# Layer 2's eight images written out, with the next image's queries placed between the last MLP tiles

## The chip, the cores and the metric

The kernel runs on one core of a Trainium2 chip. The metric is the device time of one execution in microseconds (us). The core has five engines that run hand-written programs side by side and wait for each other by semaphores: TensorE (PE: matmuls; its weight loads are listed as PEld), VectorE (DVE), ScalarE (ACT), GpSimd (POOL) and SyncE (SP), which issues the DMAs.

## The reference

The input x is 8 images of 32 x 32 pixels and 512 channels, 1024 tokens each. Layer 1 (group norm, self-attention with 8 heads, output projection, residual) is not touched. Layer 2 computes for each image:

```
x_ln   = layernorm(x)                                  # 1024 x 512
q      = x_ln @ wq + bq                                # queries
o      = gelu(depthwise_conv7x7_stride2(q))            # 16 x 16 x 512
interp = bilinear samples of x at 256 places, offset by tanh(o @ pw_w)
k = v  = interp @ wv + bv
attn   = softmax(heads(q @ mq) heads(k @ mk)^T)        # 8 heads, 1024 x 256
z      = (attn heads(v @ mv)) @ mo_w + mo_b + x
out    = gelu(layernorm(z) @ mlp_w + mlp_b) + z
```

## The kernel before

All of layer 2's matmuls split fp32 operands in a high and a low part and run three products (`three`, L825, its matmul is L830), so a tile of 128 x 512 that contracts 512 channels costs twelve matmuls: four chunks k of three. Tokens go in eight tiles t = 0 to 7 of 128 (half 0 is tiles 0 to 3, half 1 is tiles 4 to 7), channels in four tiles c.

One image passes these stages. **Normalisation of x** per token tile: centre (L812) and scale (L817) on VectorE, the high part (L820) on ScalarE, the low part (L823) on VectorE, from statistics L1529 and L1531. **Query projection** (`project`, L833): eight groups (half s, channel tile c) of twelve matmuls; VectorE evicts them into the padded image qpad (L1419), which GpSimd has zeroed (L1556). **Convolution**: 115 operations on VectorE (L1408) and 82 taps on TensorE (L1099), whose diagonal weights ScalarE makes (L1257). **Offsets, samples, keys and values.** **Attention** in 16 units of a head and half the tokens: scores (L1190, L1191), maxima, exponentials (L1334), scaling by GpSimd (L1562), transposes (L1200), low parts (L1492), output, and its low part al (L1475). **MLP stages**: in stage t TensorE does mo for tile t, then the transposes of zn (L1233) for tile t-1, then the mlp product for tile t-2. VectorE does z = mo + residual (L1510), statistics (L1512 to L1514), zl of tile t-1 (L1518), zn (L1524) once GpSimd has raised the variance to -1/2 (L1575), and ot of tile t-2 (L1551); ScalarE does zh (L1353) and the gelu (L1362), GpSimd the residual additions (L1567, four of them ahead of stage 0, the others one per stage), and the last addition (L1589). Stages 3 to 7 also normalise tiles 0 to 3 of the next image. SyncE stores each tile.

Seven images run in a loop (L1593) whose body is one image followed by a barrier over all engines that clears the semaphores (L1595); the eighth is written out behind it. Every image sits in a block of its own, and at a block's end all engines meet too. With EARLY = 2, two of the eight projection groups, (0, 0) and (0, 1), stand at the end of the image before, behind its last MLP tile; (0, 2) and (0, 3) stand at the start of the image, and while TensorE does these, VectorE normalises tiles 4 to 7. A prologue does the same for the first image.

I write pj0 to pj3 for the four projection groups of half 0, ml0 to ml7 for the mlp products, and z(t), zn(t) and so on for tile t.

## Time and profile before

| | us |
|---|---|
| median of three runs | 4412.85 (4411.47 to 4413.67) |
| the profiled execution | 4408.6 |
| its span in the trace | 4406.9 |
| layer 1 and prologue, to the first half-1 projection | 2546.0 |
| layer 2 from there, eight images | 1860.9 |
| TensorE busy over the span | 4119.7 (93%) |
| VectorE, ScalarE, GpSimd busy | 3071.6 (70%), 2523.8 (57%), 1313.1 (30%) |

The profile's times come from the one profiled execution. "Busy" counts instructions in execution; the granted clock (PEclk) is 1.00 at 2.4 GHz and 0.50 at 1.2 GHz. Idle time of an engine is given in brackets before the instruction that ends it, with what released it; "issue" stands for no releaser that the profile shows, "PEq" for TensorE's sequencer.

### The profile page before, as it was taken

To read this page: it belongs to the slowest core of one execution; us is meant where nothing else is said; L and a number is where in the kernel's file an instruction comes from. 1 tells how busy PE (TensorE), PEld (TensorE's weight loads), DVE (VectorE), ACT (ScalarE), POOL (GpSimd) and SP (SyncE) were. 2 spreads that over 40 slices of the span, in tenths; PEclk is the share of its full clock that TensorE was granted. 3 is DMA by queue.
4 is the path that set the end of the run, shared out by engine and by line. 5 is a ranking of instruction groups with operands and counts; after the bars stand their busy time and mean duration, and the time that the engine had idled before them with its cause. 6 is when DMAs were issued, how large, how long until landed. Compare 5 with 4: busy or idle time off the path is not lost. (4 is left out here: it accounts for less than half of the span.)

```text
span 4406.9 us, 65281 instructions
## 1 busy us (share of the span) xinstructions
PE 4119.7 (93%) x22762; PEld 3415.9 (78%) x22762; DVE 3071.6 (70%) x5125; ACT 2523.8 (57%) x5486; POOL 1313.1 (30%) x1423
## 2 busy tenths in 40 slices
PE   7999989989999999899999899999999898989998
PEld 6977978978878879789788577777777776767777
DVE  3983965947839839659478368677686867676867
ACT  3864845837828638558377146464646363645545
POOL 1432423422324314234234004041323223140404
PEclk9999999999999999999999899999999999999999
DMA  2221221221212212212211302030303121212212
GB/s 79 49 66 32 55 64 28 58 59 29 68 39 46 66 35 49 70 28 58 58 39 39 118 23 84 26 86 15 96 20 78 39 58 58 58 58 48 68 33 64
DMA packets 113184, 236.20 MB, mean 54 GB/s; under 512 B 17260, under 2 KB 33704, under 8 KB 112808
## 3 DMA queue, kind: packets, MB, share of 16 engines
q1 hardware_dynamic: 112808, 231.41, 19.6%
q8 instruction: 209, 3.42, 0.3%
q14 instruction: 167, 1.37, 0.1%
HBM read 80.35 MB, written 33.55 MB: 26 GB/s over the span
## 5 line engine op out<-in xcount | busy, mean ns | idle before, releaser
L560 DVE TENSOR_REDUCE a_neg_max<-a_ps 128x1 f32<-128x1024 f32 x512 | 626.2, 1224 | 396.3 <-PE a_ps L443 396.3
L577 DVE TENSOR_TENSOR a_pl<-a_ps,a_ph 128x512 fp32r<-128x512 f32 x1024 | 655.0, 680 | 11.6 <-ACT a_ph L519 8.3
L519 ACT ACTIVATE a_ph<-a_ps 128x512 fp32r<-128x512 f32 x1024 | 555.1, 593 | 188.2 <-PE a_ps L454 185.1
L526 ACT ACTIVATE a_prob<-a_ps,a_neg_max 128x1024 f32<-128x1024 f32 x512 | 572.7, 1118 | 20.5 <-DVE a_neg_max L560 20.5
L1562 POOL TENSOR_SCALAR b_prob<-b_prob,b_row_inv 128x256 f32<-128x256 f32 x512 | 247.6, 484 | 1049.2 <-DVE b_row_inv L1480 1013.3
L427 PE MATMUL a_ps<-a_ph,a_v 128*128 128x256 f32 x2048 | 550.7, 302 | 0.0
L640 POOL TENSOR_TENSOR a_qk<-a_fold_s,a_fold_r 64x256 f32<-64x256 f32 x256 | 188.4, 736 | 1213.1 <-DVE a_fold_s L568 1213.1
L454 PE MATMUL a_ps<-a_ident,a_prob 128*128 128x128 f32 x4096 | 534.4, 273 | 10.0 <-DVE a_pl L577 10.0
L454 PEld LDWEIGHTS a_ps<-a_ident,a_prob 128*128 128x128 f32 x4096 | 474.9, 140 | 86.9 <-issue 19.3
L427 PE MATMUL a_ps<-a_pl,a_v 128*128 128x256 f32 x2048 | 509.3, 282 | 0.0
L442 PE MATMUL a_ps<-a_kh,a_qs 128*128 128x512 f32 x1024 | 410.4, 401 | 31.2 <-ACT a_prob L526 13.0
L443 PE MATMUL a_ps<-a_kl,a_qs 128*128 128x512 f32 x1024 | 404.8, 395 | 0.0
L427 PEld LDWEIGHTS a_ps<-a_pl,a_v 128*128 128x128 f32 x2048 | 389.8, 190 | 0.0
L427 PEld LDWEIGHTS a_ps<-a_ph,a_v 128*128 128x128 f32 x2048 | 386.6, 189 | 0.0
L1408 DVE SCALAR_TENSOR_TENSOR b_acc<-b_qpad,b_dww,b_acc 128x256 f32<-128x256 f32 x880 | 363.9, 488 | 4.9
L1257 ACT ACTIVATE b_diag<-b_ident,b_dww 128x128 f32<-128x128 f32 x656 | 250.7, 399 | 145.9 <-PE b_ps L1099 92.9
L1099 PE MATMUL b_ps<-b_qpad,b_diag 128*128 128x256 f32 x1312 | 324.1, 408 | 0.0
L1099 PEld LDWEIGHTS b_ps<-b_qpad,b_diag 128*128 128x128 f32 x1312 | 249.4, 190 | 72.9
L251 PE MATMUL a_ps<-a_xh,wqkv_hi 128*128 128x512 f32 x512 | 212.3, 415 | 57.4 <-issue 30.9
L442 PEld LDWEIGHTS a_ps<-a_kh,a_qs 128*128 128x128 f32 x1024 | 194.0, 189 | 69.6 <-POOL a_kl L631 21.7
L1334 ACT ACTIVATE b_prob<-b_ps,b_neg_max 128x256 f32<-128x256 f32 x512 | 236.1, 479 | 18.0 <-DVE b_neg_max L1485 18.0
L555 DVE TENSOR_TENSOR a_v<-a_ps,a_v 128x512 fp32r<-128x512 f32 x64 | 44.3, 692 | 285.9 <-ACT a_v L491 285.9
(246 smaller groups left out, 9340.7 us busy)
## 6 DMA issues: line engine op xcount, KB each, us to landing
a_qs<-a_qk SPq DMA_DIRECT2D x128, 256.0 KB, 4.3
a_kl<-a_qk SPq DMA_DIRECT2D x128, 256.0 KB, 4.4
a_xtok<-in_x SPq DMA_DIRECT2D x64, 256.0 KB, 4.4
a_tok<-in_x SPq DMA_DIRECT2D x64, 256.0 KB, 4.4
x<-a_tok SPq DMA_DIRECT2D x64, 256.0 KB, 2.0
b_xs<-x SPq DMA_DIRECT2D x64, 256.0 KB, 4.9
b_qs<-b_qh SPq DMA_DIRECT2D x64, 256.0 KB, 3.0
b_qs<-b_ql SPq DMA_DIRECT2D x64, 256.0 KB, 3.8
```

The costliest lines, as they stand in the source:

```text
L427: mm = pe.matmul(ps[:, 6 + b % 2, 0:256], v[:, kt, h * P:(h + 1) * P], q_[:, b % 2, kt, :], start=kt == 0 and e == 0, stop=kt == TT - 1 an ...
L442: pe.matmul(bank, q_, kh[:, j, n], start=True, stop=False)
L443: mm = pe.matmul(bank, q_, kl[:, j, n], start=False, stop=True)
L454: mm = pe.transpose(ps[:, 4 + n % 2, kk * P:(kk + 1) * P], prob[:, u % 2, kt * P:(kt + 1) * P], ident[:])
L519: act.activation(ph[:, b % 2, 4 * g:4 * g + 4, (u % 2) * P:(u % 2 + 1) * P], ps[:, 4 + n % 2, :].rearrange("p (k q) -> p k q", k=4), ACT.C ...
L526: act.activation(prob[:, i_ % 2, :], ps[:, 2 * (i_ % 2):2 * (i_ % 2) + 2, :] .rearrange("p a b -> p (a b)"), ACT.Exp, bias=neg_max[:, i_:i ...
L560: dve.tensor_reduce(neg_max[:, i_:i_ + 1], ps[:, 2 * (i_ % 2):2 * (i_ % 2) + 2, :] .rearrange("p a b -> p (a b)"), AX, ALU.max, negate=Tru ...
L577: dve.tensor_tensor(pl[here], ps[:, 4 + n % 2, :].rearrange("p (k q) -> p k q", k=4), raw(ph[here]), ALU.subtract).then_inc(pl_ok, 1)
L1099: mm = pe.matmul(ps[:, c, 0:NS], diag[:, e % DIAGS, :], src, start=first, stop=last)
L1257: act.activation(diag[:, e % DIAGS, :], ident[:], ACT.Copy, scale=dww[:, c, n:n + 1])\
L1408: dve.scalar_tensor_tensor(dst, src, dww[:, c, n:n + 1], dst, ALU.mult, ALU.add)\
L1562: pool.tensor_scalar(prob[:, u % 2, t, :], prob[:, u % 2, t, :], row_inv[:, c:c + 1], 0.0, ALU.mult, ALU.add).then_inc(sc_ok, 1)
```

## The change

What it does:

1. **No loop.** `image(r)` is written out eight times, the barrier that cleared semaphores between images is gone, and the semaphores count on: `at(sem, n)` adds what r images have counted. Each image keeps its own block. SyncE waits for its stores only in the last image.
2. **Queries.** All four groups of half 0 stand in the previous image: pj0 between mo(7) and the transposes of tile 6, pj1 behind ml5, pj2 behind ml6, pj3 behind ml7. The prologue does four instead of two. The image starts with half 1.
3. **Tiles 4 to 7 of the next image are normalised** at the end of the previous one: tile 4 in stage 8, tile 5 in stage 9, and 6 and 7 behind the last stage (in the prologue behind the bias evictions). They reuse memory of z, so each waits for the last addition of its tile.
4. **MLP stages further apart.** The transposes take tile t-2, mlp tile t-3 (before: 1 and 2), in eleven stages instead of ten. mo uses three PSUM banks; the first three chunks of mo(0) and mo(1), 18 matmuls, stand inside the attention's last units.
5. **Values behind scores.** The first half of values(0), scores(0), the rest of values(0), values(1), scores(1), where values(0), scores(0), values(1), scores(1) stood.
6. GpSimd does six residual additions ahead of stage 0 instead of four, and zeroes the next image's qpad in stages 8, 9 and behind. PSUM banks of the queries, keys and values are renumbered to fit, and ScalarE's first diagonals wait for the mlp tiles and stores.

```diff
 
             n = slice(c * P, (c + 1) * P)
-            return three(pe, ps[:, 4 * s + c, :], (xh[s][:, k, n], xl[s][:, k, n]),
+            return three(pe, ps[:, Q_BANK[4 * s + c], :], (xh[s][:, k, n], xl[s][:, k, n]),
                          (wh["wq"][:, k, :], wl["wq"][:, k, :]), k == 0, k == CT - 1)
 
-        EARLY = 2
-
+        def prepared(dve, t, n):
+
+            centre(dve, t).then_inc(ln1, 1)
+            dve.wait_ge(ln1, n)
+            scale(dve, t).then_inc(ln_ok, 1)
 
         with nc.Block() as block:
...
-                for c in range(EARLY):
+                for c in range(CT):
                     for k in range(CT):
-                        project(pe, 0, c, k)
+                        mm = project(pe, 0, c, k)
+                    mm.then_inc(q_ps, 1)
 
                 pe.wait_ge(lo_ok, 12)
...
-        nc.all_engine_barrier(sems_to_clear=range(min(nums), max(nums) + 1))
+                dve.tensor_tensor(bmo[:], ps[:, 2, :], bo_raw[:], ALU.add).then_inc(chn, 1)
+                dve.tensor_tensor(bmlp[:], ps[:, 3, :], bm_raw[:], ALU.add).then_inc(chn, 1)
+                dve.wait_ge(rstd_ok, 2)
+                for t in range(4, TT):
+                    prepared(dve, t, t + 1)
+                for t in range(4, TT):
+                    dve.wait_ge(xh_ok, t + 1)
+                    low(dve, t).then_inc(xl_ok, 1)
+
+        nc.all_engine_barrier()
...
-        K_BANK = (6, 0, 1, 2)
-        V_BANK = (7, 6)
-
-
-        STATS_AT = {0: (0,), 1: (1, 2), 2: (3, 4), 7: (5,), 8: (6, 7)}
-        POWER_AT = (2, 9)
+        K_BANK = (6, 3, 7, 2)
+        V_BANK = (6, 7)
+        MO_BANK = (0, 1, 6)
+
+
+        STATS_AT = {0: (0,), 1: (1, 2), 2: (3, 4), 7: (5, 6), 8: (7,)}
+        POWER_AT = (2, 8)
...
+        def image(r):
+
+            more = r + 1 < n_images
+
+            def at(sem, n):
+
+                return r * EACH[sem.num] + n
...
-                    for s in range(2):
-                        for c in range(EARLY if s == 0 else 0, CT):
-                            for k in range(CT):
-                                if s == 1 and c == 0:
-                                    pe.wait_ge(xh_ok, k + 1)
-                                    pe.wait_ge(xl_ok, k + 1)
-                                mm = project(pe, s, c, k)
-                            mm.then_inc(q_ps, 1)
+                    def projection(s, c):
+
+                        for k in range(CT):
+                            if c == 0:
+                                pe.wait_ge(xh_ok, at(xh_ok, 8 * (1 - s) + 4 * s + k + 1))
+                                pe.wait_ge(xl_ok, at(xl_ok, 8 * (1 - s) + 4 * s + k + 1))
+                            mm = project(pe, s, c, k)
+                        mm.then_inc(q_ps, 1)
+
+                    for c in range(CT):
+                        if r > 0 and c < 2:
+                            pe.wait_ge(y_ok, at(y_ok, c - 1))
+                        projection(1, c)
...
+                    def mixed(t, chunks):
+
+                        if t >= 3:
+                            pe.wait_ge(z1_ok, at(z1_ok, t - 2))
+                        n = slice(t * P, (t + 1) * P)
+                        for k in chunks:
+                            if t in (0, TT // 2) or k == 0:
+                                done = 2 * GR * (k + 1) - (1 if t < TT // 2 else 0)
+                                pe.wait_ge(ah_ok, at(ah_ok, done))
+                                pe.wait_ge(al_ok, at(al_ok, done))
+                            mm = three(pe, ps[:, MO_BANK[t % 3], :], (qh[:, k, n], ql[:, k, n]),
+                                       (wh["mo"][:, k, :], wl["mo"][:, k, :]), k == 0, k == CT - 1)
+                        if CT - 1 in chunks:
+                            mm.then_inc(mo_ps, 1)
+
+                    values(0, 0)
+                    scores(0)
+                    values(0, 1)
+                    values(1, 0)
+                    values(1, 1)
+                    scores(1)
+                    for n in range(2, U + 4):
                         if n < U:
                             scores(n)
-                        if n == 0:
-                            values(1)
                         if n >= 4:
                             output(n - 4)
-                        if 2 <= n < U + 2:
+                        if n == U + 1:
+                            mixed(0, range(CT - 1))
+                        if n == U + 2:
+                            mixed(1, range(CT - 1))
+                        if n < U + 2:
                             transposes(n - 2)
 
-
-                    for t in range(TT + 2):
+                    for t in range(TT + 3):
                         if t < TT:
-                            if t >= 2:
-                                pe.wait_ge(z1_ok, t - 1)
-                            n = slice(t * P, (t + 1) * P)
-                            for k in range(CT):
-                                if t == 0:
-                                    pe.wait_ge(ah_ok, 2 * GR * (k + 1))
-                                    pe.wait_ge(al_ok, 2 * GR * (k + 1))
-                                mm = three(pe, ps[:, t % 2, :], (qh[:, k, n], ql[:, k, n]),
-                                           (wh["mo"][:, k, :], wl["mo"][:, k, :]), k == 0, k == CT - 1)
-                            mm.then_inc(mo_ps, 1)
-                        if 1 <= t <= TT:
-                            u = t - 1
-                            pe.wait_ge(zn_ok, u + 1)
+                            mixed(t, (CT - 1,) if t < 2 else range(CT))
+                        if more and t == TT:
+                            pe.wait_ge(z1_ok, at(z1_ok, TT - 1))
+                            projection(0, 0)
+                        if 2 <= t < TT + 2:
+                            u = t - 2
+                            pe.wait_ge(zn_ok, at(zn_ok, u + 1))
                             if u >= 2:
-                                pe.wait_ge(zl_ok, u - 1)
+                                pe.wait_ge(zl_ok, at(zl_ok, u - 1))
                             for k in range(CT):
                                 mm = pe.transpose(ps[:, 2 + u % 2, k * P:(k + 1) * P], zn[:, u % 2, k * P:(k + 1) * P],
                                                   ident[:])
                             mm.then_inc(zt_ps, 1)
-                        if t >= 2:
-                            u = t - 2
-                            pe.wait_ge(zl_ok, u + 1)
+                        if t >= 3:
+                            u = t - 3
+                            pe.wait_ge(zl_ok, at(zl_ok, u + 1))
                             if u >= 2:
-                                pe.wait_ge(y_ok, u - 1)
+                                pe.wait_ge(y_ok, at(y_ok, u - 1))
                             for k in range(CT):
                                 mm = three(pe, ps[:, 4 + u % 2, :], (zh[:, u % 2, k, :], zl[:, u % 2, k, :]),
                                            (wh["mlp"][:, k, :], wl["mlp"][:, k, :]), k == 0, k == CT - 1)
                             mm.then_inc(ml_ps, 1)
-                    if after is not None:
-                        pe.wait_ge(z1_ok, TT)
-                        pe.wait_ge(xh_ok, 8)
-                        pe.wait_ge(xl_ok, 8)
-                        for c in range(EARLY):
-                            for k in range(CT):
-                                project(pe, 0, c, k)
+                        if more and t >= TT:
+                            if t == TT:
+                                pe.wait_ge(z1_ok, at(z1_ok, TT))
...
+                    def next_low(w):
+
+                        dve.wait_ge(xh_ok, at(xh_ok, 8 + w + 1))
+                        low(dve, w).then_inc(xl_ok, 1)
+
+                    def next_ln(w):
+
+                        dve.wait_ge(rstd_ok, at(rstd_ok, 2 + w // 4 + 1))
+                        if w >= 4:
+                            dve.wait_ge(out_ok, at(out_ok, w + 1))
+                        prepared(dve, w, at(ln1, 8 + w + 1))
...
+                                next_ln(w)
+                        if t >= 3:
+                            u = t - 3
+                            dve.wait_ge(ml_ps, at(ml_ps, u + 1))
+                            if u >= 2 or r > 0:
+                                dve.wait_ge(o_st[u % 2], at(o_st[u % 2], 16 * (u // 2)))
                             dve.tensor_tensor(ot[:, u % 2, :], ps[:, 4 + u % 2, :], bmlp[:], ALU.add).then_inc(y_ok, 1)
+                        if more and t == TT:
+                            next_ln(4)
+                        if more and t == TT + 1:
+                            next_low(4)
+                            next_ln(5)
+                    if more:
+                        next_low(5)
+                        next_ln(6)
+                        next_low(6)
+                        next_ln(7)
+                        next_low(7)
...
-                    for t in range(4):
+                        pool.wait_ge(z_ok, at(z_ok, t + 1))
+
+                    for t in range(6):
                         residual(t)
...
+                            if t + 6 < TT:
+                                residual(t + 6)
...
-        if n_images > 1:
-            with nc.Fori(0, n_images - 1) as i:
-                image(i, x2[1:])
-                nc.all_engine_barrier(sems_to_clear=range(min(nums), max(nums) + 1))
-        image(n_images - 1)
+                            pool.wait_ge(out_ok, at(out_ok, u + 1))
+                        if more and t in (TT, TT + 1):
+                            if t == TT:
+                                pool.wait_ge(mo_ps, at(mo_ps, TT))
+                            pad(t - TT, CT + t - TT + 1)
+                    if more:
+                        for c in (2, 3):
+                            pad(c, CT + c + 1)
+
+        for r in range(n_images):
+            image(r)
```

**VectorE, end of an image and start of the next, before** (b_ot is the MLP's output tile; b_ln, b_xh and b_xl are the normalised tile with its high and low part):

```order
L1551 TENSOR_TENSOR b_ot<-b_ps,b_bmlp 128x512 [waits b_o_st0,b_ml_ps]
L1551 TENSOR_TENSOR b_ot<-b_ps,b_bmlp 128x512 [waits b_o_st1,b_ml_ps]
L1031 UNCONDITIONAL_BRANCH
L1593 REGISTER_ALU [waits barrier_Pool_Activation_PE_DVE_SP_release]
L1593 COMPARE_AND_BRANCH
L1364 UNCONDITIONAL_BRANCH
L812 SCALAR_TENSOR_TENSOR b_ln_8423<-b_xs,b_mv,b_lng 128x512 x4
L817 SCALAR_TENSOR_TENSOR b_ln_8423<-b_ln_8423,b_rstd,b_lnb 128x512 [waits b_ln1] x4
L823 TENSOR_TENSOR b_xl_8424<-b_ln_8423,b_xh_8422 128x512 [waits b_xh_ok] x4
L1419 TENSOR_TENSOR b_qpad<-b_ps,b_bqw 128x16x32 [waits b_pad_ok] x2
```

and after:

```order
L1616 TENSOR_TENSOR b_ot<-b_ps,b_bmlp 128x512 [waits b_o_st1,b_ml_ps]
L823 TENSOR_TENSOR b_xl_8424<-b_ln_8423,b_xh_8422 128x512 [waits b_xh_ok]
L812 SCALAR_TENSOR_TENSOR b_ln_8423<-b_xs,b_mv,b_lng 128x512 [waits b_out_ok,b_rstd_ok]
L817 SCALAR_TENSOR_TENSOR b_ln_8423<-b_ln_8423,b_rstd,b_lnb 128x512 [waits b_ln1]
L823 TENSOR_TENSOR b_xl_8424<-b_ln_8423,b_xh_8422 128x512 [waits b_xh_ok]
L812 SCALAR_TENSOR_TENSOR b_ln_8423<-b_xs,b_mv,b_lng 128x512 [waits b_out_ok,b_rstd_ok]
L817 SCALAR_TENSOR_TENSOR b_ln_8423<-b_ln_8423,b_rstd,b_lnb 128x512 [waits b_ln1]
L823 TENSOR_TENSOR b_xl_8424<-b_ln_8423,b_xh_8422 128x512 [waits b_xh_ok]
L1068 UNCONDITIONAL_BRANCH
L1434 UNCONDITIONAL_BRANCH [waits barrier_Pool_Activation_PE_DVE_SP_release]
L1476 TENSOR_TENSOR b_qpad<-b_ps,b_bqw 128x16x32 [waits b_q_ps,b_pad_ok] x5
```

The normalisation of half 1, which stood behind the boundary four tiles at a time, now stands ahead of it, tile by tile, behind the last ot.

**TensorE at the boundary, before** (b_wq is the projection's weight):

```order
L830 MATMUL b_ps<-b_wq_hi,b_xl_8421 128x512
L1031 UNCONDITIONAL_BRANCH
L1593 REGISTER_ALU [waits barrier_Pool_Activation_PE_DVE_SP_release]
L1593 COMPARE_AND_BRANCH
L1079 UNCONDITIONAL_BRANCH
L830 MATMUL b_ps<-b_wq_hi,b_xh_8419 128x512
```

and after:

```order
L830 MATMUL b_ps<-b_wq_hi,b_xl_8421 128x512
L1068 UNCONDITIONAL_BRANCH
L1117 UNCONDITIONAL_BRANCH [waits barrier_Pool_Activation_PE_DVE_SP_release]
L830 MATMUL b_ps<-b_wq_hi,b_xh_8422 128x512 [waits b_xl_ok,b_xh_ok,b_y_ok]
```

The projection on the boundary's far side read half 0 without a wait and now reads half 1 and waits for its high and low parts; the compare-and-branch of the loop is gone, a wait for the barrier's release is still there.

**TensorE between MLP tiles 5 and 6, before** (b_zn is transposed by b_ident):

```order
L830 MATMUL b_ps<-b_mlp_lo,b_zh 128x512
L830 MATMUL b_ps<-b_mlp_hi,b_zl 128x512
L1233 MATMUL b_ps<-b_ident,b_zn 128x128 [waits b_zl_ok,b_zn_ok]
L1233 MATMUL b_ps<-b_ident,b_zn 128x128 x3
L830 MATMUL b_ps<-b_mlp_hi,b_zh 128x512 [waits b_y_ok,b_zl_ok]
L830 MATMUL b_ps<-b_mlp_lo,b_zh 128x512
```

and after, between pj0 and ml5:

```order
L830 MATMUL b_ps<-b_wq_hi,b_xh_8419 128x512 [waits b_xl_ok,b_xh_ok]
L830 MATMUL b_ps<-b_wq_lo,b_xh_8419 128x512
L830 MATMUL b_ps<-b_wq_hi,b_xl_8421 128x512
L1298 MATMUL b_ps<-b_ident,b_zn 128x128 [waits b_zl_ok,b_zn_ok]
L1298 MATMUL b_ps<-b_ident,b_zn 128x128 x3
L830 MATMUL b_ps<-b_mlp_hi,b_zh 128x512 [waits b_y_ok,b_zl_ok]
```

The transposes (L1233 before, L1298 after) now stand behind pj0's last chunk, which has a wait of its own for the fourth tile of half 0.

## Rows read from the trace of the kernel before

**Rows 1.** TensorE's windows by image: us, then busy time (instructions) per engine, PEclk, DMA share, GB/s.

```profile
2546.02:2780.94 234.92, 219.62 (x1053) 172.76 (x1053) 171.68 (x326) 122.28 (x321) 63.26 (x94) 0.99 0.20 55
...
3251.39:3487.10 235.71, 218.66 (x1053) 171.85 (x1053) 172.76 (x328) 122.84 (x321) 63.28 (x94) 0.99 0.20 54
...
3957.77:4189.22 231.45, 218.37 (x1054) 171.58 (x1052) 171.63 (x326) 120.86 (x318) 63.28 (x94) 0.99 0.20 55
...
2780.94:2942.68 161.74, 156.79 (x782) 122.70 (x781) 118.56 (x229) 101.42 (x278) 34.89 (x68) 1.00 0.21 50
2942.68:3016.36 73.68, 62.84 (x274) 50.09 (x272) 53.64 (x98) 21.28 (x43) 28.33 (x27) 0.95 0.18 65
```

**Rows 2.** TensorE's waits over seven images: total us, how many, longest us.

```profile
PE b_ps L1233 <- DVE b_zn L1524: 39.1, 28, 2.3
PE b_ps L830 <- issue: 31.6, 6, 6.0
PE b_ps L1200 <- POOL b_prob L1562: 24.1, 21, 1.4
```

**Rows 3.** Timeline of one image boundary: start us, duration us, engine, line, operation, count [idle before].

```profile
3008.01 2.74 DVE L812 SCALAR_TENSOR_TENSOR b_ln<-b_xs,b_mv,b_lng 128x512 f32<-128x512 f32 x4 [8.80 <-issue]
...
3009.23 0.79 PE L830 MATMUL b_ps<-b_wq_hi,b_xh 128*128 128x512 f32 x1 [5.25 <-issue]
...
3014.05 2.18 ACT L820 ACTIVATE b_xh<-b_ln 128x512 fp32r<-128x512 f32 x4
```

**Rows 4.** Windows of about 3.4 us with the granted clock of each.

```profile
2992.08:2995.49 3.41, 3.41 (x10) 2.62 (x9) 2.19 (x5) 1.11 (x2) 1.29 (x1) 0.50 0.00 0
3009.20:3012.50 3.30, 3.27 (x8) 2.60 (x9) 3.30 (x6) 3.29 (x12) 1.53 (x2) 0.50 0.02 7
3012.60:3016.00 3.40, 3.40 (x16) 2.79 (x16) 2.10 (x5) 3.40 (x10) 0.00 (x0) 1.00 0.00 0
```

**Rows 5.** Timeline of attention end and first MLP stages, TensorE, VectorE and GpSimd.

```profile
2938.45 1.09 PE L1200 MATMUL b_ps<-b_ident,b_prob 128*128 128x128 f32 x8 [0.73 <-POOL b_prob L1562]
...
2943.51 0.69 DVE L1475 TENSOR_TENSOR b_ql<-b_ps,b_qh 64x512 fp32r<-64x512 f32 x1 [1.20 <-ACT b_qh L1317]
...
2945.64 0.69 DVE L1510 TENSOR_TENSOR b_z<-b_ps,b_z 128x512 f32<-128x512 f32 x1 [1.44 <-PE b_ps L830]
...
2948.20 1.59 DVE L1524 TENSOR_SCALAR b_zn<-b_z,b_zmv,b_zrs 128x512 f32<-128x512 f32 x1 [0.73 <-POOL b_zrs L1575]
...
2948.24 1.26 POOL L1567 TENSOR_TENSOR b_z<-b_z,b_bmo 128x512 f32<-128x512 f32 x1
...
2950.52 0.67 DVE L1510 TENSOR_TENSOR b_z<-b_ps,b_z 128x512 f32<-128x512 f32 x1
...
2956.18 0.67 DVE L1510 TENSOR_TENSOR b_z<-b_ps,b_z 128x512 f32<-128x512 f32 x1
...
2958.79 1.55 DVE L1524 TENSOR_SCALAR b_zn<-b_z,b_zmv,b_zrs 128x512 f32<-128x512 f32 x1 [0.20 <-POOL b_zrs L1575]
```

**Rows 6.** Timeline of one steady MLP stage on VectorE.

```profile
2975.14 0.68 DVE L1510 TENSOR_TENSOR b_z<-b_ps,b_z 128x512 f32<-128x512 f32 x1
...
2978.07 0.55 DVE L1524 TENSOR_SCALAR b_zn<-b_z,b_zmv,b_zrs 128x512 f32<-128x512 f32 x1 [0.52 <-POOL b_zrs L1575]
...
2978.54 0.69 DVE L823 TENSOR_TENSOR b_xl<-b_ln,b_xh 128x512 fp32r<-128x512 f32 x1
...
2979.14 0.75 DVE L812 SCALAR_TENSOR_TENSOR b_ln<-b_xs,b_mv,b_lng 128x512 f32<-128x512 f32 x1
...
2980.59 0.68 DVE L1551 TENSOR_TENSOR b_ot<-b_ps,b_bmlp 128x512 f32<-128x512 f32 x1
...
2981.19 0.68 DVE L1510 TENSOR_TENSOR b_z<-b_ps,b_z 128x512 f32<-128x512 f32 x1
```

**Rows 7.** Timeline of the restart behind the prologue, VectorE and TensorE.

```profile
2538.58 2.74 DVE L812 SCALAR_TENSOR_TENSOR b_ln<-b_xs,b_mv,b_lng 128x512 f32<-128x512 f32 x4 [1.21 <-PEq L1017]
...
2538.64 0.77 PE L830 MATMUL b_ps<-b_wq_hi,b_xh 128*128 128x512 f32 x1 [2.60 <-PEq L1017]
```

336 lines of the change are left out of this document (174 added, 162 removed).

## The prediction

> **What bounds the kernel now.** I read the windows by image first [rows 1]. Layer 2 is eight near-equal periods: each runs from the start of the half-1 query projection of one image to the same point of the next, 234.92 to 235.71 us for the six that pass the loop's end and 231.45 for the seventh, which leaves the loop (sum of the seven: 4189.22 - 2546.02 = 1643.2, mean 234.74). TensorE is busy some 219 of each. One period splits in 161.74 from that start to the first mo matmul, with the engine 97% busy, and 73.68 of mo, MLP and image boundary, where it is busy 62.84. The change touches the second piece above all.
>
> Then the list of TensorE's waits over the seven periods [rows 2]: 39.1 us for zn, 31.6 for "issue" (six times, 5.2 on average: the loop's end), 24.1 for the scaled probabilities. So some 5.6 us of waits for zn, 5 of boundary and 3.4 at the attention's ends stand in a period.
>
> The boundary [rows 3] shows which engine restarts late: all stop, TensorE comes back after 5.25 us idle, VectorE after 8.80, and VectorE then normalises tiles 4 to 7 (2.74 for the four centre operations, as long again for scale, then the high parts on ScalarE) while TensorE projects. Around it the granted clock falls to half, 0.50 (1.2 GHz of the 2.4): 8 matmuls in 3.30 us where the next 3.40 hold 16 [rows 4], so each such stretch of about 3.4 us costs 1.7. A second one, 10 matmuls in 3.41, follows the wait of 2.3 for zn(7) in this image [rows 2, 4].
>
> Last, VectorE in the MLP stages [rows 5, 6]: stages 4 to 7 repeat every 6.05 us with only 0.52 idle. TensorE's own work for one stage is 24 matmuls and four transposes, 5.8 to 5.95. VectorE is already as full as TensorE there: whatever is moved onto it is not hidden.
>
> **The change, part by part.** Call A' the end of the last attention output.
>
> *Start of the image to A'.* Eighteen mo matmuls come before A' instead of behind it: 18 x 0.23 (sixteen in 3.40 us are fifteen intervals of 0.23 [rows 4]) = +4.15. They fill the wait of 0.73 for scaled probabilities at the attention's end [rows 5] and most of a shorter one behind it: -0.95 (bounds -0.7 and -2). Values behind scores moves the same matmuls round; the wait for the first probabilities is ended by VectorE's and GpSimd's chain from scores(1), ahead of which the same matmuls stand, so I give it -0.2 (bounds 0 and -2.7: of the three waits for probabilities per image, 24.1 us in 21 times, two stand there [rows 2]). 161.74 + 4.15 - 0.95 - 0.2 = 164.75.
>
> *A' to the last low part of tiles 0 to 3: VectorE's chain.* z(0) comes at A' + 1.45, behind the last al, which starts 0.83 after the output and takes 0.69 [rows 5]. Stage 0 takes 4.88 and stage 1 5.66, as now [rows 5]: zn is 1.59 beside GpSimd's residual addition and 0.55 without it [rows 6], and residuals 6 and 7 still stand beside zn(0) and zn(1). Stages 2 and 3 lose that (1.55 - 0.55 each): z to zn 2.61 [rows 5], zn to the next 0.47, two statistics with their variance 1.8 (in stage 1 two take 1.6: zn(1) to z(2) is 3.12, zn(0) to z(1), with one, 2.32) give 4.9 for stage 2; 2.6 + 0.47 + 1.45 (centre and scale) + 0.60 (ot) = 5.1 for stage 3. Stages 4 to 6 are 6.04 each as now [rows 6]. Stage 7 is z to zn 2.93, 0.47, two statistics 1.6 and low 0.60: 5.66 with its hop. In all 1.45 + 4.88 + 5.66 + 4.9 + 5.1 + 18.1 + 5.66 = 45.75. TensorE has less to do in these stages and waits at four places: 1.5 and 1.7 for zn(0), zn(1), 3.5 for the first zl (stages now lag 2 and 3, so the first MLP tile starts later with nothing put ahead of it) and 2 to 2.6 at the last chunk of pj0 for low(3). Of the waits for zn the change thus removes only 2.28 for zn(7), and puts in two new ones.
>
> *From there TensorE leads.* 0.70 (rest of pj0) + 0.36 + 2.8 + 2.8 + 0.36 + 2.8 + 2.8 + 2.8 (transposes, MLP 5, pj1, transposes, MLP 6, pj2, MLP 7; twelve matmuls are 2.8) = 15.4: MLP 7 ends at 61.15.
>
> *The tail behind MLP 7* is what the change adds. The order of VectorE shows it: ot(7) 0.60, low(5) 0.60, centre and scale 1.54, high(6) on ScalarE 0.70 with its hop, low(6) 0.60, centre and scale 1.54, high 0.70, low(7) 0.68 = 7.0 [rows 3, 6]. The only cover is pj3, 2.8. Then one barrier, since each image keeps its block: the prologue's end shows VectorE idle 1.21 for two [rows 7], so 0.6 for one. 61.15 + 7.0 + 0.6 = 68.7. TensorE is idle 4.7 us at the boundary, against 5.2 now: the loop's cost goes, and the moved normalisation takes its place. Before, groups (0, 2) and (0, 3) at the image's start cover part of this normalisation and (0, 0) and (0, 1) the MLP's last tile; now three of the four are spent earlier, between the MLP tiles.
>
> *Clock and port.* One stretch at half clock behind that idle time, +1.7 (bounds 0 and 3.4 [rows 4]). GpSimd's last addition may stand beside low(5), centre(6), scale(6), which read two SBUF operands. The nearest row is zn beside the residual addition, 1.0 longer for an addition of 1.26 [rows 5, 6]; the bounds are 0 and 1.3, and I take half, 0.6.
> The Trainium skill (SBUF — State Buffer, section on the two separate sides) says that a VectorE operation with two SBUF inputs and a GpSimd one that reads SBUF hold a shared port exclusively, one blocking the other whole. The trace agrees for zn, 1.59 beside the residual addition and 0.55 without. By the rule the tail would cost 1.3 instead of half of it, seven times 0.7, and the sum would be 4434.
>
> *Period:* 164.75 + 68.7 + 1.7 + 0.6 = 235.75, against the mean 234.74: +1.0, seven times +7.
>
> *Prologue.* Two more projections, 2 x 2.8 = +5.6, which were at the first image's start as cover. Behind the last bias matmul the same chain runs (evictions, centre, scale, high, low): now 2546.02 - (2538.64 - 2.60) = 9.98 [rows 1, 7]; then 1.3 + 4 x 1.45 + 2.5 + 0.8 of barrier = 10.4. With a stretch at half clock (1.5) +7.5. Bounds +5.5 and +11.
>
> *Last image.* No next image, so no cover is wanted: A shifts by +3.0 as above; VectorE's stages are the same less the ones that lose the port conflict (-2); one more stage of lag puts +0.3: +1.3.
>
> Semaphores counting on, the last stores not awaited (TensorE's queries behind MLP 7 covered their landing), the table load gone from ScalarE (it stood beside VectorE's centre operations) and the pads moved into GpSimd's idle time cost or give nothing: ScalarE and GpSimd are idle for half a period and more, and without that cover a pad would be late by some 1.3 us.
>
> Sum: 7 + 7.5 + 1.3 = +15.8. Against the profiled run's own 4408.6 (its span 4406.9 and 1.7 around it) that is 4424.4; the median of the runs, 4412.85, lies 4.25 above that run, and a difference carries over: **about 4429**.
>
> **Rivals.**
> (a) *Faster: the loop's end was the price.* The seventh period has the same work and no jump back, and is 4 us shorter [rows 1]. If each boundary becomes like it, 6 x -3.9 = -23, and with the prologue's +7.5 it ends at about 4397. For it: the six are alike and TensorE is released by nothing but "issue". Against it: the order puts 7.0 us of VectorE chain behind MLP 7 with 2.8 of cover. It decides at the point where that chain fits into pj3.
> The Trainium skill (Runtime: NRT & Kernel Launch, section Instruction fetch mechanics) says that a taken branch to code outside the window forces a fetch, and prefers unrolling; the trace agrees in that loop-backs idle 5.2 and the loop's exit 2.1 [rows 2].
> (b) *Same: the boundary's half clock goes*, since the idle time there is split in waits for one tile after the other. Without the 1.7 the period is 234.05, seven times -0.7, in all +4: about 4417. For it: the half clock follows the long idle time; against it: 4.7 is hardly less than 5.2.
> (c) *Slower, by more: two falls of the clock.* The new wait at pj0 (2 to 2.6 us) and the one at the first MLP tile (3.5) are as long as the wait of 2.3 for zn(7) behind which the clock fell now [rows 4]: +1.7 to +3.4 more in each image, seven times, about 4445. Against it: part of this fall's 1.7 is in the old period too. It decides whether the clock falls behind both.
> (d) *The change doesn't do what it says:* the barrier is not gone. The order shows each engine's block still ending in a wait for the release; this is in the sum already. If it cost as much as the loop's (5 us in addition to the chain), the total would be +45; I hold that for unlikely, since no jump back stands there.
>
> **How the numbers follow.** My forecast 0.42; (c) 0.12 and (d) with its own price 0.04, all slower; (b) 0.25, within 0.2%; (a) 0.17, faster. A measurement of this kernel can tell about 0.2% from no change, here 8.8 us: 4404 to 4421.7. Of the forecast's own mass (4418 to 4438) a tenth lies below 4421.7. So faster 0.17, same 0.29, slower 0.54. The range of 8 in 10 reaches from 4399, where (a)'s upper part begins, over (b) to 4447, which takes in the middle of (c).
>
> **What the changed profile would show.** TensorE idle 4 to 5.5 us at each image boundary, ended by xl (VectorE, low part), no longer by "issue"; the chain ot(7), low, centre, scale, low behind MLP 7 of about 7 us; waits of about 3.5 for the first zl and 2 for low(3); zn at 1.59 only in stages 0 and 1; periods near 235.7, all seven alike; the first half-1 projection about 7.5 later than now. It is wrong if the boundary idles under 3 us, or if the MLP stages take other than 6.0.

## The result

The changed kernel takes 4440.2 us (median of 4 runs, 4431.25 to 4441.43), the kernel before 4412.16 (4408.43 to 4413.67). The ratio is 1.006 with a 95% interval of 1.0043 to 1.0078: slower by 28 us. The profiled execution of the changed kernel took 4431.25, its span is 4429.5; it is the fastest of the four, and its span is 22.6 above that of before (4406.9).

The 22.6 lie in three places. The first half-1 projection starts at 2549.18 instead of 2546.02 (+3.2). From there the seven periods sum to 4210.31 - 2549.18 = 1661.1 instead of 1643.2 (+17.9, so 2.6 each), and the last image takes 219.2 instead of 217.7 (+1.5).

The seven periods as one window each, before and changed (us, then busy time of PE, PEld, DVE, ACT, POOL, PEclk, DMA share, GB/s):

```profile
2546.02:4189.22 1643.20, 1533.83 (x7365) 1205.57 (x7365) 1201.95 (x2278) 854.33 (x2234) 442.84 (x658) 0.99 0.20 55
2549.18:4210.31 1661.13, 1542.77 (x7365) 1218.91 (x7365) 1207.82 (x2276) 840.28 (x2221) 450.48 (x662) 0.97 0.20 54
```

TensorE runs the same 7365 matmuls in both. It is idle for 118.4 us instead of 109.4 and busy for 1542.8 instead of 1533.8: half of the 17.9 is waiting, the other half is matmuls that ran at the lower granted clock.

The windows by image of the changed kernel, with one image split at the end of the attention output, answer to [rows 1]. Columns: stretch, us, busy time (instructions) of PE, PEld, DVE, ACT, POOL, PEclk, DMA share, GB/s.

```profile
2786.03:3022.77 236.74, 219.42 (x1053) 173.13 (x1053) 172.36 (x326) 119.79 (x318) 63.65 (x94) 0.98 0.20 54
3022.77:3263.05 240.28, 223.90 (x1053) 177.63 (x1053) 172.82 (x326) 119.97 (x318) 63.65 (x94) 0.95 0.19 53
3735.69:3971.51 235.82, 218.96 (x1053) 173.06 (x1053) 172.32 (x326) 119.79 (x318) 63.62 (x94) 0.98 0.20 54
2786.03:2952.77 166.74, 162.34 (x798) 127.52 (x799) 117.23 (x226) 103.97 (x291) 37.18 (x70) 0.99 0.21 51
2952.77:3022.77 70.00, 57.08 (x256) 45.60 (x254) 55.13 (x100) 15.81 (x27) 26.47 (x25) 0.97 0.18 61
```

A plain period is 235.8 to 236.9. The one of 240.28 has the mean clock 0.95, the other two listed have 0.98. An image's first piece is 166.74 (161.74 before: five more, of which 4.1 are the moved mo matmuls), its second 70.00 (73.68 before).

TensorE's waits over seven images (total us, how many, longest) answer to [rows 2]:

```profile
PE b_ps L830 <- PEq L1068: 39.4, 7, 5.6
PE b_ps L830 <- DVE b_zl L1587: 22.9, 7, 3.3
PE b_ps L1298 <- DVE b_zn L1593: 20.3, 14, 1.5
...
PE b_ps L1236 <- ACT b_prob L1396: 10.1, 7, 1.4
PE b_ps L1249 <- POOL b_prob L1643: 9.5, 7, 1.4
...
PE b_ps L830 <- DVE b_xl L823: 5.9, 7, 1.1
```

The wait of 31.6 for "issue" is now one of 39.4 at the block's branch (5.6 in each image, L1068). The waits for zn fell from 39.1 to 20.3 (L1298 is the old L1233), but 22.9 for the first zl and 5.9 for low parts are new.

What stands behind the 5.6 is seen in the timeline of VectorE, GpSimd and TensorE at a boundary, which answers to [rows 3]:

```profile
3014.42 0.69 DVE L1616 TENSOR_TENSOR b_ot<-b_ps,b_bmlp 128x512 f32<-128x512 f32 x1 [1.83 <-PE b_ps L830]
3015.03 0.68 DVE L823 TENSOR_TENSOR b_xl<-b_ln,b_xh 128x512 fp32r<-128x512 f32 x1
...
3016.41 1.66 DVE L817 SCALAR_TENSOR_TENSOR b_ln<-b_ln,b_rstd,b_lnb 128x512 f32<-128x512 f32 x1
3018.76 0.69 DVE L823 TENSOR_TENSOR b_xl<-b_ln,b_xh 128x512 fp32r<-128x512 f32 x1 [0.69 <-ACT b_xh L820]
...
3021.60 0.69 DVE L823 TENSOR_TENSOR b_xl<-b_ln,b_xh 128x512 fp32r<-128x512 f32 x1 [0.69 <-ACT b_xh L820]
```

```profile
3015.92 1.59 POOL L1670 TENSOR_TENSOR b_ot<-b_ot,b_z 128x512 f32<-128x512 f32 x1 [2.51 <-ACT b_ot L1428]
```

```profile
3022.77 0.77 PE L830 MATMUL b_ps<-b_wq_hi,b_xh 128*128 128x512 f32 x1 [5.63 <-PEq L1068]
```

The last MLP tile is there at 3014.4, and ot(7), the low parts of tiles 5, 6 and 7 with the centre and scale of 6 and 7 end at 3021.60 + 0.69 = 3022.29, 7.87 later. pj3 covers 2.7 of it; TensorE stands still for 5.63 and starts 0.48 behind VectorE's last operation. The scale operation beside GpSimd's last addition takes 1.66 instead of 0.75.

The granted clock of three stretches answers to [rows 4]:

```profile
2967.24:2970.65 3.41, 3.32 (x8) 2.64 (x9) 3.07 (x9) 0.00 (x0) 1.15 (x2) 0.50 0.00 0
3022.80:3026.20 3.40, 3.40 (x8) 2.72 (x9) 2.37 (x4) 3.40 (x13) 0.00 (x0) 0.50 0.00 0
3134.49:3141.32 6.83, 5.84 (x22) 5.35 (x23) 4.74 (x8) 4.66 (x18) 3.70 (x8) 0.50 0.57 128
```

The clock is at 0.50 behind the wait for the first zl, behind the boundary, and, in one image of this execution, at the start of the attention for 6.83 us. Added up from the trace's clock levels, the eight periods of layer 2 spend 46 us at half clock before and 88 after. From 2540 us of each trace on, which takes in the end of the prologue, it is 50 and 96 (the measure of the table below), and ahead of 2540, where the two kernels do nearly the same, 173 and 160.

Of the four runs of the changed kernel the profiled one has a mean granted clock of 0.971, the other three 0.968 to 0.969. A difference of 0.002 to 0.003 of 4440 us is 9 to 13 us at most, and these three runs are 8.4 to 10.2 us longer: an estimate that lays the whole difference between the runs to the clock.

### The profile page after: what moved, and what is told of

It is laid out like the page before. It is cut to its first block and busy times, and to the rows that moved or that the text cites. A ratio compares the mean times of both kernels' runs of the same rounds, so it can differ in the third digit from the quotient of the medians.

```text
span 4429.5 us, 64969 instructions
## 1 busy us (share of the span) xinstructions
PE 4124.4 (93%) x22762; PEld 3427.2 (77%) x22762; DVE 3076.7 (69%) x5125; ACT 2507.8 (57%) x5473; POOL 1314.4 (30%) x1423
## 5 line engine op out<-in xcount | busy, mean ns | idle before, releaser
L577 DVE TENSOR_TENSOR a_pl<-a_ps,a_ph 128x512 fp32r<-128x512 f32 x1024 | 654.7, 680 | 11.6 <-ACT a_ph L519 8.3
```

The lines of the kernel that those rows point to most:

```text
L577: dve.tensor_tensor(pl[here], ps[:, 4 + n % 2, :].rearrange("p (k q) -> p k q", k=4), raw(ph[here]), ALU.subtract).then_inc(pl_ok, 1)
```

## Experiments

The written-out loop alone, one block, the old order of values and scores 1 in the changed kernel ran on one chip; mo back, the two with queries last, and scores 1 in the written-out kernel on a second; old distances and the two combinations on a third, each time with the kernel before beside them. Ratios are to the kernel before, with 95% intervals. Differences from the changed kernel are differences of medians between chips, on which the kernel before had 4409.1 to 4412.5, so 3 us of them can be the chip's. Medians in us:

| kernel | median | ratio | at half clock from 2540 us on, profiled run |
|---|---|---|---|
| before | 4409 to 4413 | 1 | 50 |
| changed | 4440.2 | 1.006 (1.0043 to 1.0078) | 96 |
| before, loop written out | 4379.3 | 0.9927 (0.9913 to 0.994) | 18 |
| ... and scores 1 ahead of values 1 | 4375.9 | 0.9922 (0.9909 to 0.9935) | 12 |
| changed, one block | 4421.8 | 1.0026 (1.0016 to 1.0036) | 106 |
| changed, old order of values | 4446.3 | 1.0078 (1.0064 to 1.0091) | 167 |
| changed, scores 1 ahead of values 1 | 4423.5 | 1.0032 (1.0021 to 1.0042) | 113 |
| changed, mo back | 4428.3 | 1.0037 (1.0024 to 1.005) | 123 |
| changed, queries last | 4407.0 | 0.9986 (0.9978 to 0.9995) | 58 |
| changed, one block and queries last | 4401.5 | 0.9977 (0.9968 to 0.9985) | 82 |
| changed, old stage distances | 4425.7 | 1.003 (1.0018 to 1.0041) | 110 |
| changed, one block, queries last, scores 1, old distances | 4371.6 | 0.9904 (0.9889 to 0.9919) | 61 |
| the same with mo back | 4356.3 | 0.9871 (0.9856 to 0.9886) | 26 |

My theory was that VectorE's chain sets the boundary and the stages. The rivals: the loop's jump was the price of the boundary, and the rest of the change is harmless; or the barrier is the price.

### The loop written out, nothing else

```diff
-            with nc.Fori(0, n_images - 1) as i:
+            for i in range(n_images - 1):
                 image(i, x2[1:])
                 nc.all_engine_barrier(sems_to_clear=range(min(nums), max(nums) + 1))
```

> The kernel before with its seven-image loop written out and nothing else changed: the barrier that clears the semaphores stays between images. My theory of the boundary says that the jump back is the difference between the six periods of 235.4 us and the seventh of 231.45, so all periods come to about 231.5 and the kernel is 20 to 24 us faster than before (ratio 0.9947). The rival, that the barrier with its clearing makes the 5.2 us of idle time whatever the jump, expects periods of 235 and no change.

Measured: 0.9927, which is 32 us of the 4412 (30 by the medians side by side, 4379.3 against 4409.1), so more than the 24. TensorE's waits over seven images and two periods:

```profile
PE b_ps L1233 <- DVE b_zn L1524: 39.0, 28, 2.3
...
PE b_ps L830 <- PEq L1595: 11.6, 7, 2.2
...
PE b_ps L830 <- DVE b_xl L823: 3.0, 7, 0.4
```

```profile
3008.26:3238.57 230.31, 218.31 (x1053) 171.66 (x1053) 171.45 (x326) 119.35 (x318) 63.00 (x94) 0.99 0.20 56
3238.57:3469.16 230.59, 217.03 (x1053) 170.41 (x1053) 171.46 (x326) 119.38 (x318) 63.02 (x94) 1.00 0.20 55
```

The boundary's idle time is 11.6 / 7 = 1.7 instead of 5.2, with both barriers still there. So the jump back cost 3.6 of the 5.2 [rows 2]. The trace also shows what happens at the jump: at each of the loop's six passes three packets of the instruction queues, two of 8 KB and one of 16, start 2.4 to 3.3 us ahead of TensorE's first matmul, inside its idle time. At the loop's exit and at the seven boundaries here these three are absent, and the whole run has 197 and 156 packets on the two instruction queues against 209 and 167. The periods are 230.0 to 231.2: 0.3 to 1.4 less than the one at the old loop's exit [rows 1]. The rest of the gain is the clock. Before, some 6.8 us at half clock stand around each of the loop's six boundaries [rows 4]; here one stretch of 3.41 stands in every second image, one of the four at the first boundary and three behind zn(7). Over the seven periods TensorE is idle 89.2 us instead of 109.4 and busy 1524.6 instead of 1533.8: of the 29.5 us that they are shorter, 20 are idle time and 9 the clock. The first rival was right on the loop and understated it. What it had wrong is that the rest is harmless: the change has this gain in it and still ends 28 us above, so its other parts cost about 60.

### The changed kernel in one block

```diff
-            with nc.Block() as block:
-                @block.tensor
+                @parts["tensor"].append          # and so for each engine
...
+        with nc.Block() as block:
+            for name, programs in parts.items():
+                def whole(engine, programs=programs):
+                    for program in programs:
+                        program(engine)
+                getattr(block, name)(whole)
```

> The changed kernel with all eight images of layer 2 in one block, so that no barrier and no branch stands between images; every engine's instructions and order stay. If VectorE's chain behind the last MLP tile sets the boundary, the wait of TensorE stays, only 0.5 of barrier goes and the chunks for tiles 4 to 6 may run ahead of tile 7 (9 matmuls, 2.1 us): the boundary's idle time falls from 5.6 to about 3, and the kernel is 15 to 22 us faster than the changed one (about 4415 to 4422). If the barrier alone set it, idle time goes to under 1 and it is 35 us faster. If the barrier costs nothing, no change.

Measured: 4421.8, 18 us less than the changed kernel, inside what my theory expected. The wait did not go, it changed its name:

```profile
PE b_ps L830 <- DVE b_xl L823: 26.1, 21, 1.9
```

26.1 us in 21 waits, three in each image (3.7 us together), for low parts: one at pj0 (0.5) and two at the start of half 1 (1.1 and 1.9), so 3.0 at the boundary. The barrier is worth 0.5 and the chunks that run ahead of it 2; VectorE's chain is the rest.

### Queries behind the last MLP tile

```diff
-                        if more and t >= TT:
-                            if t == TT:
-                                pe.wait_ge(z1_ok, at(z1_ok, TT))
-                            projection(0, 1 + t - TT)
+                    if more:
+                        pe.wait_ge(z1_ok, at(z1_ok, TT))
+                        for c in range(1, CT):
+                            projection(0, c)
```

> The changed kernel with pj1, pj2 and pj3 behind the last MLP tile instead of one behind each of ml5, ml6 and ml7. My theory says that VectorE's chain of 7.9 us behind the last MLP tile had 2.8 of cover; now it has 8.4, and the last MLP tile ends up to 5.6 earlier. Expected: boundary idle time of TensorE from 5.6 to 0.5 to 1.5 with its clock fall gone or rarer, about 1 us of new waits between the MLP tiles, each image 4 to 6 us shorter, 28 to 42 us in all (about 4400 to 4412). Rival: the same wait only moves between the MLP tiles (zl of tiles 6 and 7 late), no change.

> Both edits together: one block and pj1 to pj3 behind the last MLP tile. Expected: no idle time of TensorE at the boundary at all, since nothing but the tiles' low parts is waited for; 2 to 4 us per image less than one block alone (4421.8), about 4390 to 4405. Rival: the barrier hides nothing once the cover is right, the same time as with the queries last alone.

Measured: 4407.0, 33 us less than the changed kernel, and 4401.5 with one block, both inside what was expected. TensorE's waits with the queries last, in blocks:

```profile
PE b_ps L830 <- DVE b_zl L1587: 34.2, 14, 3.3
...
PE b_ps L830 <- DVE b_xl L823: 6.0, 7, 1.3
PE b_ps L830 <- PEq L1068: 5.4, 7, 1.1
```

The boundary's idle time fell from 5.6 to 5.4 / 7 = 0.8, the waits for zl rose by 1.6 (34.2 against 22.9: the MLP product of tile 7 now waits), and the half clock behind the boundary is gone. By the traces TensorE is idle 22 us less over the seven periods (96.2 against 118.4) and busy 11 us less (1531.7 against 1542.8). This is the largest part of the change's cost, and it is its second item: next image's queries between the last MLP tiles. One block adds only 5 us once the cover is right, and the intervals of the two ratios overlap; no idle time is left at its boundary, but its profiled run has the clock fall at the attention's start in five of eight images, which the kernel with the queries last alone has in one.

### The mo matmuls taken back

```diff
-                        if n == U + 1:
-                            mixed(0, range(CT - 1))
-                        if n == U + 2:
-                            mixed(1, range(CT - 1))
...
-                            mixed(t, (CT - 1,) if t < 2 else range(CT))
+                            mixed(t, range(CT))
```

> The changed kernel with the 18 mo matmuls taken back out of the attention's last units to the MLP stages 0 and 1. VectorE's chain from z(0) on sets the time to the boundary. Counted from the end of the attention output of the kernel before (A), z(0) starts at A + 2.96 there and, by the trace of the changed kernel, at A + 4.65. So my theory expects each image 1 to 1.7 us shorter, 8 to 13 us in all against the changed kernel, though TensorE's waits of 1.0 at the attention's end come back; the wait at the first MLP tile (3.3) falls to about 1. Rival: the filled waits are worth their 1.0 per image, and this kernel is 8 us slower than the changed one.

Measured: 4428.3, 12 us less, though the intervals of the two ratios overlap (1.0024 to 1.005 and 1.0043 to 1.0078). It did not go as I expected. The wait at the first MLP tile stayed 3.3, and the plain periods of this profile, 235.5 to 235.8, are hardly below the 235.8 to 236.9 of the changed kernel:

```profile
PE b_ps L830 <- DVE b_zl L1583: 22.9, 7, 3.3
PE b_ps L1249 <- POOL b_prob L1639: 14.7, 14, 1.4
...
PE b_ps L1294 <- DVE b_zn L1589: 3.4, 7, 0.5
```

The waits for zn fell from 20.3 to 3.4, those for probabilities rose from 9.5 to 14.7 and a shorter one came back. The sum of all waits is 11 us smaller, which agrees with the 12. The seven periods of this one execution are only 4.4 us shorter, since TensorE is busy 6.7 us more in them (1549.5 against 1542.8) with more time at half clock; the profiled run (4434.06) was the slowest of the five.

### The stages' old distances

```diff
-                        if 2 <= t < TT + 2:
-                            u = t - 2
+                        if 1 <= t <= TT:
+                            u = t - 1
                             pe.wait_ge(zn_ok, at(zn_ok, u + 1))
...
-                        if t >= 3:
-                            u = t - 3
+                        if t >= 2:
+                            u = t - 2
                             pe.wait_ge(zl_ok, at(zl_ok, u + 1))
...                                          # the other engines' stages likewise, ten instead of eleven
```

> The changed kernel with the MLP stages' old distances: transposes one tile behind mo, the MLP product two tiles behind, ten stages; pj1 behind ml6, pj2 behind ml7, pj3 behind that. The high part of tile 5 goes behind the last gelu. Theory: the wait of 3.3 for the first zl is there because nothing stands ahead of the first MLP product; with the old distances mo(2) does, and the last MLP tile ends 2.8 to 5.6 earlier for VectorE's chain behind it. Expected: that wait gone, one of about 2.3 back before the last transposes or the last MLP product, boundary idle time 4 to 6 with 5.6 of cover; each image 2 to 4 us shorter, 16 to 32 us in all against the changed kernel (4440). Rival: VectorE's chain sets the time whatever TensorE's distance, and nothing changes.

Measured: 4425.7, 14 us less, just under the 16 to 32 that I expected. The waits show why not more:

```profile
PE b_ps L830 <- PEq L1068: 40.2, 7, 5.7
PE b_ps L1298 <- DVE b_zn L1592: 29.6, 8, 4.2
```

The waits for the first zl (3.3) and of zn(1) are gone, and zn(0) alone is waited for 4.2 in each image: with three quarters of mo(0) and mo(1) already done in the attention, only six matmuls stand ahead of the first transposes. At the boundary the idle time is 5.7 as before, although the last MLP tile has 5.6 of queries behind it: VectorE's chain now starts earlier but has tile 5 in it as well. So I read the two moved items as working against each other: mo ahead needs the longer distance, and the longer distance opens the wait for zl.

### The order of values and scores

```diff
                     values(0, 0)
-                    scores(0)
                     values(0, 1)
+                    scores(0)
```

> The changed kernel with only the order of values and scores put back (values 0, scores 0, values 1, scores 1). The trace of the changed kernel idles 3.2 us per image at the attention's start, that of before 2.7. Theory: the new order costs 0.5 us per image, 4 us in all, and this kernel is 4 us faster than the changed one, some more if the falls of the clock at the attention's start (one image of the profiled run, 3.4 us) go too. Rival: the order costs nothing, the same time as the changed kernel.

Measured: 4446.3, 6 us slower than the changed kernel where I expected 4 faster. All five runs (4443.0 to 4450.1) are slower than all four of the changed kernel (4431.3 to 4441.4), but on another chip, and the intervals of the ratios overlap. The old order does idle less (waits of 16.7 us at the attention's start over seven images, 21.3 in the changed kernel), but in this profile every image has the clock fall there. A period and one such stretch:

```profile
3030.09:3269.05 238.96, 222.99 (x1053) 176.83 (x1053) 172.75 (x326) 119.96 (x318) 63.87 (x94) 0.96 0.19 54
3139.99:3146.82 6.83, 6.25 (x27) 5.76 (x28) 4.94 (x8) 5.69 (x20) 3.86 (x8) 0.50 0.64 143
```

Over 6.83 us at half clock, 27 matmuls are started. All seven periods are 238.9 to 239.5. TensorE is idle 6 us less over them than in the changed kernel (112.0 against 118.4) and busy 18 us more (1561.2 against 1542.8). The mean granted clock of the five runs is 0.963 to 0.966, of the changed kernel's 0.968 to 0.971. So if the changed order was worth some 6 us on this ground, it was by the clock and not by the waits.

```diff
                     values(0, 1)
+                    scores(1)
                     values(1, 0)
                     values(1, 1)
-                    scores(1)
...                                          # values(1) one unit later on ScalarE and VectorE too
```

> The changed kernel with scores 1 moved ahead of values 1 (scores 0, second half of values 0, scores 1, values 1). Theory: the two waits of 1.4 us at the attention's start are there because the second maximum waits for scores 1, which stand behind all values; moved ahead by 2.8 us of matmuls, both waits go and each image is 2 to 2.8 us shorter, 16 to 22 us in all against the changed kernel (about 4418 to 4424). Rival: the waits hang on VectorE's, ScalarE's and GpSimd's chain of the first units whatever the place of scores 1, and nothing changes.

Measured: 4423.5, 17 us less than the changed kernel, at the lower end in size. In this profile:

```profile
PE b_ps L1249 <- POOL b_prob L1642: 9.7, 7, 1.4
...
PE b_ps L1236 <- ACT b_prob L1396: 4.2, 7, 0.6
```

One of the two waits went from 1.45 to 0.6, the other stayed at 1.4: 0.9 per image, 7 us in all. Profile against profile the gain is 6 us (4425.0 against 4431.25), which is these waits. The medians differ by 10 more. Some of it can be the clock: the eight runs have a mean of 0.968 to 0.971, the changed kernel's three slower ones 0.968 to 0.969, and 0.001 of 4440 is 4 us by an estimate. The rest isn't shown.

> The kernel before with the loop written out (4379.3) and scores 1 ahead of values 1. In the changed kernel this edit took 16.7 us, of which its trace shows 0.9 per image as less idle time and the rest as fewer falls of the clock at the attention's start, which the unrolled kernel has none of. Expected: 1 us per image, 8 us in all, about 4371. Rival: the waits move to the scores of unit 2 and nothing changes.

Here, where no clock falls there to be saved, the same edit gave 4375.9 against 4379.3. That is 3 us, or 7 if each is set against the kernel before on its own chip (4412.5 and 4409.1), and the intervals of the ratios overlap: less than the 8 us expected, perhaps nothing. The waits for probabilities stayed (23.2 us against 23.7 over seven images).

### All together

> The changed kernel with one block, pj1 to pj3 behind the last MLP tile, scores 1 ahead of values 1 and the old distances of the MLP stages. The single gains against 4440 were 18, 33, 17; the first two together 39. If scores 1 add 8 to 15 and the distances 10 to 20, it comes to about 4370 to 4380, level with the kernel before whose loop is written out (4379). If the distances give nothing on this ground, about 4388.

> The same with the 18 mo matmuls taken back to the MLP stages. Theory: with VectorE's chain bounding the stages, z(0) earlier by 1.7 against waits of 1.0 that come back: 0 to 6 us faster than without this edit. Rival: once the tail has cover TensorE's own idle time counts and the 1.0 per image is lost, 8 us slower.

Measured: 4371.6, inside the 4370 to 4380, and 4356.3. With mo taken back it is 1.3% faster than before (0.9871, 0.9856 to 0.9886), 84 us less than the changed kernel and 23 less than the kernel before with its loop written out. I had expected 0 to 6 from mo back; it gave 15. The one wait of 4.2 for zn(0) is replaced by shorter ones:

```profile
PE b_ps L1296 <- DVE b_zn L1587: 20.6, 14, 1.5
PE b_ps L830 <- DVE b_xl L823: 17.0, 14, 1.3
PE b_ps L1251 <- POOL b_prob L1637: 14.9, 14, 1.4
```

```profile
3234.40:3460.20 225.80, 216.10 (x1053) 170.48 (x1052) 171.78 (x326) 119.57 (x317) 63.56 (x95) 1.00 0.21 57
```

20.6 us for zn against 29.4 in the one without, but 14.9 against 9.8 for probabilities, and 1.9 and 1.1 more for low parts. In sum the waits hardly change: TensorE is idle 67.2 us over the seven periods without mo back and 66.7 with it. What changes is the clock. Without it, a stretch at half clock stands at the wait of 4.2 or behind it in every one of the eight images; with it, no wait in the periods is above 1.5, and the MLP stages and boundaries have no such stretch. TensorE is busy 8.2 us less (1519.6 against 1527.8), the seven periods are 8.7 shorter, the last image 2.9. The best period is 225.8.

## Why the prediction was right, and where not

The forecast, slower by 16 us at 4429, gave the sign and the places; the range 4399 to 4447 holds 4440.2, but it is wide enough to hold a gain too. The size, 28, is 1.75 times the 16, and it would be further off if two misses had not worked against each other. From profile to profile I had 15.8 and it is 22.6: the seven periods gave 10.9 more than forecast, the prologue 4.3 less, which is luck, and the last image 1.5 (1.3). The medians add 5.4, because the kernel before has its median 3.6 above its profiled run and the changed one 9.0. I had taken that distance to be the same. By its steps:

- **VectorE's chain.** From A' to the last low part of tiles 0 to 3 I had 45.75; the trace has 2998.67 - 2952.77 = 45.9. MLP 7 ends at A' + 61.65 (I had 61.15). Stage by stage it is 4.88, 5.66, 4.90, 5.12 and 6.04, as forecast. The rows of before carried this part.
- **The tail behind MLP 7:** 7.0 plus 0.6 for the port, measured 7.87: the conflict is 0.9 on one scale operation, inside its bounds. Barrier 0.48 (0.6). A' to the next start is 70.0 against 69.3. Given cover (queries last) the same chain costs 33 us less, so the cause is shown.
- **Idle time at the boundary:** 5.6, forecast 4.7, which left the port term out: with it 5.3. The MLP stages took 6.04, so neither of the prediction's signs of being wrong came up.
- **First zl:** 3.28 (3.5). **Low(3) at pj0:** 0.5 to 1.1 instead of 2 to 2.6, since TensorE came there later, behind a stretch at half clock that the wait took up: with a stretch of 6.83 us behind the first zl it is 0.54 to 0.59, with one of 3.41 it is 0.98 to 1.11.
- **Attention's start, wrong in sign:** -0.2 forecast, +0.3 measured (3.0 us idle per image on average against 2.7: 2.8 in five of the seven, and in the other two 0.37 and 1.28 more for a DMA of the keys' low part). What stood ahead of scores(1) was the same, but scores(0) moved forward while scores(1) did not, so the first wait passed from the first transposes to the scores of the fourth unit (L1236).
- **Clock, mis-sized:** this is the term that carries most of the miss. I took one stretch of 1.7 per period, as the price of the boundary. The eight periods have 42 us more at half clock than before, where the sum implied no more than one stretch in place of two, and TensorE is busy 9 us longer over seven of them. The stretch behind the boundary reaches 2.8 to 6.1 us into the next image. It falls behind the first zl too, which was my rival (c), and at the attention's start in one image here (that period is 240.28, 4 longer). Rival (c) happened in part: the stretch behind the first zl is there in all seven, but it lies where VectorE leads. From the end of the wait for zn(0) to the next image's start it is 64.2 us in six of the seven periods, whether that stretch lasts 3.41 or 6.83. The one at the attention costs its full 3.4. The median 4440 is 9 above the profiled run; no profile of such a run is on record, only its lower mean clock (0.968 to 0.969 against 0.971).
- **Prologue, +3.2 instead of +7.5:** the two more projections add what I said (first to last matmul of half 0 there: 2500.78 to 2511.95 against 2501.83 to 2507.51, +5.5), and from the last bias matmul to half 1 it is 10.33 (10.4). That the start of half 1 moved by only 3.2 lies ahead of them and between: the first projection starts 1.05 earlier, and from the last one of half 0 to the last bias matmul it takes 1.6 less. Ahead of 2540 us this execution spends some 12 us less at half clock. I take the difference to be that and nothing of the change, which no run here tests.
- **Periods:** +2.6 each instead of +1.0: 0.5 from the attention's start, the rest from the clock and, by 0.7 in the period shown above, from the piece behind A'. Five of the seven are 235.8 to 236.9 (forecast 235.75 and all alike), the other two 238.8 and 240.3. The 240.3 has the fall at the attention; the 238.8 has the longest stretch behind its boundary (6.1 us into the image, against 2.9 in the one before) and the wait of 1.28 for the keys.
- **The loop.** I counted the loop's cost as gone and the chain as put in its place, which is what happens. But I took the gain of writing it out as 23, from the seventh period; alone it is 32. With the chain covered, the kernel comes to 4407.0, and to 4401.5 in one block, near the 4397 of rival (a). Its condition, that the chain must fit behind pj3, was the right test.

What is open: why the clock falls at the attention's start in some images and executions and not in others; what item 6 of the change is worth by itself; and the two last fractions of a microsecond of low parts in the best kernel (17.0 us in 14 waits).

## What to carry to other kernels

Write out the loop first and measure that alone: here the plain edit of one line gave some 30 us, and the scheduling around it took 60. A wait that is filled by work taken from elsewhere opens one where that work was the cover; compare the chain of the second engine with the cover at both places before moving anything. Judge an edit on the ground it will stand on: scores 1 gave 17 us on the changed kernel and 3 to 7, not clear of the noise, on the written-out one. And compare idle time and busy time apart: taking mo back made the last step of 15 us with the same sum of waits.

## What the runs showed of the hardware

A jump back at the end of a loop body of 1053 TensorE matmuls cost 3.6 us of TensorE's idle time on each pass, over barriers that cost 1.7 together. The Trainium skill (Runtime: NRT & Kernel Launch, section Instruction fetch mechanics) says that a taken branch outside the window forces a fetch; the trace agrees, with three packets of the instruction queues in the idle time at each pass and none of these at the loop's exit, and 5.2 us idle against 1.7. For which engine a packet is the trace doesn't say.

The granted clock was worth about as much as any schedule. Time at half clock from 2540 us on went from 12 to 167 us between kernels that do the same matmuls in their seven periods (7365 in the trace, 7364 in some), and TensorE's busy time over the seven from 1519.6 us in the best kernel to 1561.2 in the one with the old order, and its idle time from 66.7 in the best to 118.4 in the changed one. With the old order of values the clock fell at the same place in every image, with less idle time there than in the kernel where it rarely fell.

The Trainium skill (SBUF — State Buffer, section on the two separate sides) on the shared port says that a VectorE operation with two SBUF inputs and a GpSimd one that reads SBUF lock each other out. The trace agrees: scale, which has two, took 1.66 beside an addition on GpSimd that took 1.59, against 0.75 and 1.3 alone. It is 0.9 longer and not the whole 1.3 of the prediction's upper bound; the addition had started 0.49 us ahead of it. The prediction's own case, zn at 1.59 against 0.55, agrees in its times, but zn has one SBUF input of 128x512 and two of 128x1, so it doesn't show the rule for two inputs of full size.
